# Audio tower on one core: two-part first-layer samples, weight remainders in the convolutions' tail, and another order at attention's entry

**Trace summary.** How to read it: one execution, slowest core, us unless ns; L and a number is a source line. 1 busy time by engine, 2 the same in 40 slices (tenths; PEclk the granted TensorE clock), 3 DMA queues, 4 the chain that set the end, 5 groups by cost and what they waited for, 6 DMA issues and landing times. The chain is left out here.

```text
span 571.8 us, 11633 instructions
## 1 busy us (share of the span) xinstructions
PE 535.3 (94%) x4089; PEld 485.1 (85%) x4089; DVE 333.6 (58%) x744; ACT 283.4 (50%) x428; POOL 290.0 (51%) x344
## 2 busy tenths in 40 slices
PE   4888999999999999999999999784999999999997
PEld 3677898989889898898899999584578889999997
DVE  3767777777768686777544344339269856222112
ACT  1455666576766667676644445465155534211211
POOL 3563657585857566666343344317915500044444
PEclk9988999999999999999999999988799999999999
DMA  6300000000000000000052000030000011500001
GB/s 160 94 0 1 3 0 0 0 0 0 0 0 0 0 0 0 0 0 1 1 220 113 2 1 1 2 125 1 0 1 2 1 47 39 222 1 1 1 0 42
DMA packets 6295, 15.46 MB, mean 27 GB/s; under 512 B 1360, under 2 KB 4975, under 8 KB 5496
## 3 DMA queue, kind: packets, MB, share of 16 engines
q1 hardware_dynamic: 6264, 15.03, 7.7%
HBM read 13.83 MB, written 1.20 MB: 26 GB/s over the span
## 5 line engine op out<-in xcount | busy, mean ns | idle before, releaser
L579 PE MATMUL ps<-shared,x 128*128 128x128 f32 (+1 forms) x792 | 128.8, 312 | 0.6 <-ACT x L910 0.6
L903 ACT ACTIVATE sq<-ps 128x512 f32<-128x512 f32 (+3 forms) x107 | 60.0, 561 | 132.2 <-PE ps L589 75.2
L579 PEld LDWEIGHTS ps<-shared,x 128*128 128x128 f32 x792 | 110.8, 192 | 10.6 <-issue 4.3
L1076 POOL TENSOR_TENSOR rstd<-vare,neg_half 128x4 f32<-128x4 f32 (+3 forms) x107 | 105.7, 988 | 9.7 <-POOL vare L1073 2.6
L1225 DVE TENSOR_REDUCE var<-sq 128x4 f32<-128x512 f32 (+3 forms) x107 | 67.8, 634 | 48.8 <-ACT sq L903 48.5
L579 PE MATMUL ps<-shared,early 128*128 128x128 f32 x672 | 93.3, 281 | 2.0 <-ACT early L910 2.0
L1073 POOL TENSOR_TENSOR vare<-var,eps 128x4 f32<-128x4 f32 (+3 forms) x107 | 21.7, 202 | 142.8 <-DVE var L1225 142.8
L579 PEld LDWEIGHTS ps<-shared,early 128*128 128x128 f32 x672 | 83.7, 193 | 5.1 <-ACT early L910 2.7
L1068 POOL TENSOR_TENSOR rstd<-vare,neg_half 128x10 f32<-128x10 f32 x40 | 78.2, 1957 | 9.0 <-DVE vare L1189 7.1
L1232 DVE TENSOR_TENSOR yn<-ps,rstd 128x512 f32<-128x512 f32 (+3 forms) x107 | 68.2, 638 | 11.6 <-POOL rstd L1076 11.5
L910 ACT ACTIVATE x<-ps,col 128x512 f32<-128x512 f32 (+3 forms) x96 | 71.2, 741 | 6.6 <-PE ps L624 6.6
(11 more groups left out here) (189 smaller groups left out, 940.8 us busy)
## 6 DMA issues: line engine op xcount, KB each, us to landing
x<-gate_table SPq DMA_DIRECT2D x1, 3072.0 KB, 10.9
shared<-in_down SPq DMA_DIRECT2D x1, 1728.0 KB, 6.8
wg_a<-in_gate SPq DMA_DIRECT2D x1, 1152.0 KB, 5.0
wg_b<-in_gate SPq DMA_DIRECT2D x1, 1152.0 KB, 8.7
wu_a<-in_up SPq DMA_DIRECT2D x1, 1152.0 KB, 11.0
wu_b<-in_up SPq DMA_DIRECT2D x1, 1152.0 KB, 13.3
shared<-in_x SPq DMA_DIRECT2D x2, 450.0 KB, 7.1
shared<-in_conv_w SPq DMA_DIRECT2D x1, 640.0 KB, 8.9
```

Of the source, the lines that this page charges most:

```text
L579: return nc.tensor.matmul(prod[g.bank][:, P * t:P * (t + wide)], src[:, P * frame:P * frame + P], cw[:, base + block:base + block + wide, ...
L903: nc.scalar.activation(sq[:, g.par, 0:g.tiles * P], prod[g.bank][:, 0:g.tiles * P], ACT.Square, scale=P ** -0.5).then_inc(sq_done, 1)
L1076: pool.tensor_tensor(rstd[:, g.par, 0:t], vare[:, g.par, 0:t], neg_half[:, 0:t], ALU.pow).then_inc(rstd_done, 1)
```

**Old kernel.**

| what | value |
|---|---|
| median of 3 runs | 572.39 us |
| the profiled execution: time, span | 573.65 us, 571.8 us |
| granted TensorE clock, mean | 0.982 |
| TensorE busy | 535.3 us (94%) |
| VectorE, ScalarE, GpSimd busy | 333.6, 283.4, 290.0 us |
| TensorE busy, 100 to 300 us (conv loop) | 199.2 of 200 us |
| TensorE busy, 300 to 350 us (first part of the tail) | 49.76 of 50 us |
| GpSimd busy, 310 to 320 us | 3.62 of 10 us |
| TensorE busy, 365 to 370 us and 370 to 375 us | 3.16 and 3.79 of 5 us, clock 1.00 and 0.72 |
| TensorE busy and clock, 390 to 395 us | 2.31 of 5 us, clock 1.00 |
| 395 to 400 us | 0.00 of 5 us, clock 0.61 |
| 400 to 405 us | 4.52 of 5 us, clock 0.50 |
| 405 to 410 us | 5.00 of 5 us, clock 0.87 |
| one query product's pass, 128x384 f32 (L744, L745) | 0.64 us from 400.48 on, 0.32 us from about 406 on |
| four bf16 turns of samples (L556) | from 202.72 us, the next product starts at 202.95 |
| four f32 turns of 128x128 (L624) | from 201.28 us, the next product starts at 201.71 |

**Reference program.**

```python
h = x[:, None, :]                                  # 64 clips x 4000 samples
for w, g, b, s in zip(conv_ws, ln_gs, ln_bs, strides):   # layer 0: 10 taps, stride 5; then 3 3 3 3 2 2 taps, stride 2
    h = conv1d(h, w, s)                            # 128 channels
    h = gelu(layernorm_over_channels(h) * g + b)   # exact gelu
h = layernorm(h) @ proj_w + proj_b                 # 64 clips x 12 frames x 192
h = h + attention(layernorm(h))                    # 12 heads of 16
h = h + ffn(layernorm(h))                          # 8 experts, top 2, a shared expert, a sigmoid gate
```

**Modification.**

- Layer 0: a sample and a weight are an fp32r value and its remainder instead of three bf16 terms; three products in 30 rows per frame, four frames to a turn. A batch of 8 frames is two f32 turns of 120 rows and four fp32r products of 256 columns, against four bf16 turns and two bf16 products of 512 columns. The split of a chunk has 3 steps instead of 5. The eight frames of a batch lie in the ring in the order SPOT.
- The rounding (ScalarE, and for the upper rows VectorE) and the subtractions (GpSimd, and for the lower rows VectorE) of the experts' weights are cut into pieces that stand between the tail's groups, from number 84 on, instead of after the tail and at attention's entry. The buffers in x2 change places.
- TensorE has four more filler matmuls ahead of each of the last two groups.
- Attention's entry: GpSimd writes the ones of vext before the token statistics. VectorE normalizes the first four token tiles between the statistics of the tiles 5 and 6, and the second four after its first copy of turned tokens. ScalarE loads the table of Exp ahead of attention.

```diff
+SPOT = [0, 4, 2, 6, 1, 5, 3, 7]
-SPLIT_STEPS = 5
-CONSTS = 5
+SPLIT_STEPS = 3
+CONSTS = 4
+QUAD = 4
+TERM = 3 * TAPS0
+TROWS = QUAD * TERM
-PIECES = 2
-PIECE = HC * P // PIECES
+SHARE = HC * P
+AT_X2 = 2 * SHARE
+HIGH_AT, HIGH_PIECES = 84, 4
+REST_HIGH_AT, REST_PIECES = 92, 2
+LOW_AT = 85
+TOP_AT = (84, 86, 88, 90)
+REST_LOW_AT = 93
...
-                for k in range(BATCH_T // 2):
-                    last = nc.tensor.transpose(term_ps[:, P * k:P * k + P],
-                                               terms[:, t0 + 2 * k:t0 + 2 * k + 2, :].rearrange("p t k -> p (t k)"), id_b[:, :])
+                for k in range(2):
+                    frames = terms[:, t0 + QUAD * k:t0 + QUAD * (k + 1), :].rearrange("p t k -> p (t k)").bitcast(F32)
+                    last = nc.tensor.transpose(term_ps[:, P * k:P * k + P], frames, id_f[:, :])
...
-                nc.tensor.matmul(c0_ps[:, 0, :], w0_stack[0:64, :], termsT[0:64, :], start=True, stop=True)
-                nc.tensor.matmul(c0_ps[:, 1, :], w0_stack[64:128, :], termsT[64:128, :],
-                                 start=True, stop=True).then_inc(conv0_done, 1)
+                for k in range(QUAD):
+                    at = 2 * P * (k // 2)
+                    last = nc.tensor.matmul(c0_ps[:, k % 2, at:at + 2 * P], w0_quad[0:TROWS, k, :],
+                                            termsT[0:TROWS, :], start=True, stop=True)
+                last.then_inc(conv0_done, 1)
...
+                if g.n >= GROUPS - 2:
+                    keep_clock(4, 7)
                 multiply(g)
...
+                if 0 <= g.n - HIGH_AT < 2 * HIGH_PIECES:
+                    high_piece(g.n - HIGH_AT)
+                if 0 <= g.n - REST_HIGH_AT < 2 * REST_PIECES:
+                    rest_high_piece(g.n - REST_HIGH_AT)
...
-            act.wait_ge(conv_done, GROUPS)
-            act.wait_ge(ffn_in, 64)
-            for k in range(2):
-                for p in range(PIECES):
-                    w = slice(PIECE * p, PIECE * (p + 1))
-                    nc.scalar.activation(gu_high[k][:, w], gu_raw[k][0][:, w], ACT.Copy).then_inc(high_made, 1)
...
-            low, high = slice(E - P, 2 * (E - P)), slice(0, E - P)
-            for rows in (low, high):
-                for k in range(2):
-                    for p in range(PIECES):
-                        w = slice(PIECE * p, PIECE * (p + 1))
-                        nc.scalar.activation(rest_high[low, k, w] if rows is low else gu_rest[k][high, w],
-                                             gu_raw[k][1][rows, w], ACT.Copy).then_inc(rest_high_made, 1)
+            nc.scalar.activation(table_warm[:, :], neg_half[:, 0:1], ACT.Exp)
...
-            pool.memset(terms[:, :, :], 0.0).then_inc(consts, 1)
...
+            def low_piece(j):
+
+                if j == 0:
+                    pool.wait_ge(ffn_in, 64)
+                pool.wait_ge(high_made, j + 1)
+                k, w = piece(j, HIGH_PIECES)
+                pool.tensor_tensor(gu_low[k][:, w], gu_raw[k][0][:, w], gu_high[k][:, w], ALU.subtract).then_inc(low_made, 1)
             for g in [group(ITERS - 1, NS - 1)] + TAIL:
                 rstd_group(g)
+                if 0 <= g.n - LOW_AT < 2 * HIGH_PIECES:
+                    low_piece(g.n - LOW_AT)
...
+            pool.memset(vext, 1.0).then_inc(v_ones, 1)
             for t in range(2):
                 rstd_tokens(2 + t, ln_stats, 2 * t + 2, TT, 4 * t, 4 * t + 4)
-            pool.memset(vext, 1.0).then_inc(v_ones, 1)
-
-
-            pool.wait_ge(tok_rstd, 4)
-            pool.wait_ge(v_ones, 1)
-            for rest in range(2):
-                if rest == 1:
-                    pool.wait_ge(low_made, 2 * PIECES)
-                for k in range(2):
-                    for p in range(PIECES):
-                        w = slice(PIECE * p, PIECE * (p + 1))
-                        if rest == 0:
-                            low = slice(E - P, 2 * (E - P))
-                            pool.wait_ge(rest_high_made, PIECES * k + p + 1)
-                            pool.tensor_tensor(gu_rest[k][low, w], gu_raw[k][1][low, w], rest_high[low, k, w],
-                                               ALU.subtract).then_inc(low_made, 1)
-                        else:
-                            pool.wait_ge(high_made, PIECES * k + p + 1)
-                            pool.tensor_tensor(gu_low[k][:, w], gu_raw[k][0][:, w], gu_high[k][:, w],
-                                               ALU.subtract).then_inc(low_made, 1)
...
-                nc.vector.tensor_copy(termsT[:, :], term_ps[:, 0:512]).then_inc(terms_copied, 1)
+                nc.vector.tensor_copy(termsT[0:TROWS, :], term_ps).then_inc(terms_copied, 1)
...
-                        made = nc.vector.tensor_copy(section(0, 3), again(xs, 3))
-                    elif step == 2:
-                        made = nc.vector.tensor_tensor(xrest[:, some, :], xs[:, some, :], t[:, :, 0:TAPS0], ALU.subtract)
-                    elif step == 3:
-                        made = nc.vector.tensor_copy(section(3, 2), again(xrest, 2))
+                        made = nc.vector.tensor_copy(t[:, :, 0:2 * TAPS0].rearrange("p t (s k) -> p t s k", k=TAPS0),
+                                                     xs[:, some, :].unsqueeze(2).to_broadcast([P, n, 2, TAPS0]))
                     else:
-                        made = nc.vector.tensor_tensor(t[:, :, 5 * TAPS0:6 * TAPS0], xrest[:, some, :],
-                                                       t[:, :, 3 * TAPS0:4 * TAPS0], ALU.subtract)
+                        made = nc.vector.tensor_tensor(t[:, :, 2 * TAPS0:3 * TAPS0], xs[:, some, :], t[:, :, 0:TAPS0], ALU.subtract)
...
+                if g.n in TOP_AT:
+                    round_top(TOP_AT.index(g.n))
+                if 0 <= g.n - REST_LOW_AT < 2 * REST_PIECES:
+                    rest_low_piece(g.n - REST_LOW_AT)
...
                 for a in range(4 * t, 4 * t + 4):
+                    if a == 6:
+                        norm_tokens(0, 0, h1)
                     dve.wait_ge(h1_ready, a // 2 + 1)
...
-            norm_tokens(0, 0, h1)
-            norm_tokens(0, 1, h1)
             dve.wait_ge(att_in, ATT_LOADS * 16)
             copy_tokens(0, 0, 2)
+            norm_tokens(0, 1, h1)
```

More of the change, by code:

```diff
@@ L254, with last_reader @@
 GROUPS = BEFORE_TAIL + len(TAIL)
+def last_reader(frame):
+    return max(g.n for g in TAIL if g.layer == 3 and 2 * g.out + 1 < frame)
+FREE_LOW, FREE_MID = last_reader(AT_X2 // P), last_reader(2 * AT_X2 // P)
 FLN_BANK = [GROUPS % BANKS, (GROUPS + 1) % BANKS]
@@ L274, in back, with audio_tower @@
                       out=g.out - STEP2 if g.layer == 2 else g.out)
-def audio_tower(nc: bass.Bass, x, conv_w, w0_rows, pick_term, diagonal, shift, columns, ident, ident_b, proj, proj_b, wq, wk, wv, wo,
+def audio_tower(nc: bass.Bass, x, conv_w, w0_rows, pick_term, diagonal, shift, columns, ident, proj, proj_b, wq, wk, wv, wo,
                 router, gate, up, down, token_rows, rank, out):
@@ L295, in audio_tower @@
         w0rest = sb("w0rest", [P, P])
-        w0term = sb("w0term", [P, 3, P], BF16)
-        w0_stack = sb("w0_stack", [P, P], BF16)
-        pick_sb = sb("pick_sb", [P, 3])
+        w0high = sb("w0high", [P, P], F32R)
+        w0_quad = sb("w0_quad", [P, QUAD, P], F32R)
+        pick_sb = sb("pick_sb", [P, 2 + QUAD])
         w0T = sb("w0T", [P, GROW])
@@ L316, in audio_tower @@
         xs = sb("xs", [P, CHUNK, TAPS0])
-        xrest = sb("xrest", [P, CHUNK, TAPS0])
-        terms = sb("terms", [P, RING0, 64], BF16)
-        termsT = sb("termsT", [P, 512], BF16)
+        terms = sb("terms", [P, RING0, TERM], F32R)
+        termsT = sb("termsT", [P, 2 * P], F32R)
         sq = sb("sq", [P, 2, 512])
@@ L360, in audio_tower @@
         kT = x1[:, 0:3 * TOK].rearrange("p (c t) -> p c t", t=TOK)
-        att = x2[0:TT, 0:4 * HEADS * TT].rearrange("p (four h k) -> p four h k", four=4, k=TT)
+        att = x2[0:TT, AT_X2:AT_X2 + 4 * HEADS * TT].rearrange("p (four h k) -> p four h k", four=4, k=TT)
         attT = [b.rearrange("p (h k) -> p h k", k=TT)
-                for b in (x2[0:TT, 4 * HEADS * TT:5 * HEADS * TT], x3[0:TT, 0:HEADS * TT])]
-        vext = x2[0:TT, 5 * HEADS * TT:5 * HEADS * TT + NT * HEADS * 32].rearrange(
+                for b in (x2[0:TT, AT_X2 + 4 * HEADS * TT:AT_X2 + 5 * HEADS * TT], x3[0:TT, 0:HEADS * TT])]
+        vext = x2[0:TT, AT_X2 + 5 * HEADS * TT:AT_X2 + 5 * HEADS * TT + NT * HEADS * 32].rearrange(
             "p (a h d) -> p a h d", h=HEADS, d=32)
-        hidden = x2[:, 0:HIDDEN_SLOTS * TOK].rearrange("p (c t) -> p c t", t=TOK)
+        hidden = x2[:, AT_X2:AT_X2 + HIDDEN_SLOTS * TOK].rearrange("p (c t) -> p c t", t=TOK)
         gu_raw = ((wg_a, wg_b), (wu_a, wu_b))
-        gu_high = [x2_r[:, HIDDEN_SLOTS * TOK + HC * P * k:HIDDEN_SLOTS * TOK + HC * P * (k + 1)] for k in range(2)]
+        gu_high = [x2_r[:, SHARE * k:SHARE * (k + 1)] for k in range(2)]
         gu_low = [wg_a_r[:, :], wu_a_r[:, :]]
@@ L378, in audio_tower @@
```

(76 more changed lines are left out.)

16 lines of the change are left out of this document (5 added, 11 removed).

**Outcome.** New time over old: 0.9757, so faster.

The kernel after the change takes 558.3 us (median of 4 runs, 556.82 to 558.35) against 572.08 us before (4 runs, 570.58 to 572.65). The ratio is 0.9757, with a 95% interval of 0.9732 to 0.9782. Some executions of a kernel take over 1.5% more than its fastest one, at a lower mean clock, and every ratio here leaves those out. The profiled execution of after took 558.27 us, with a span of 556.5 us, against 573.65 and 571.8 us.

The account below looks back on a forecast made before the run. Two stretches decide: the conv loop, paced by TensorE's instruction starts, and attention's entry, where TensorE idled for normalizations. 572.4 + 6.5 - 0.5 - 7.8 - 2.7 + 0.5 = 568.4, with some half clock won 567.8 us; range 563.5 to 572.5.

Parts of the forecast that it names:

- the entry of attention: Attention's entry: normalizations no longer wait while GpSimd writes ones and subtracts; forecast -10.5 us to the first scores.
- price for a batch of the first layer: Conv loop: four fp32r products replace two bf16 ones, 0.48 against 0.32 us; +0.13 us a batch, +6.5 us over 50.
- The first query product 7.8 us earlier: Attention's entry: the first query product starts near 392.7 instead of 400.5 us, -7.8 us.
- 2.7 us more from the clock kept: Attention's entry: the first eight passes took 0.64 us each at half clock, later ones 0.32; keeping the clock gives -2.7 us.
- The switch of type about as dear as now: Conv loop, each first-layer batch: changing type costs about what it did before, so it adds nothing to the +0.13 us.
- Nothing else in the loop: Conv loop: TensorE is never short of work; VectorE's two dropped steps lie behind it, giving only 0.5 us at the start.
- The start -0.5 us: Start, before layer 1: the two VectorE steps dropped from each chunk give back only some 0.5 us.
- The pieces in the tail +0.5 us: Tail from group 84 on: rounding and subtracting move in, GpSimd busy 3.6 us in 10 and TensorE full; +0.5 us.
- a little of half clock won at 370 to 375: Near 370 to 375 us: some half clock may be won, taking the forecast from 568.4 to 567.8 us.

**Why the prediction missed.**

The prediction, 567.8 us in a range from 563.5 to 572.5, had the direction right and the time 9.5 us too high. Its main step, the entry of attention, came out; its price for a batch of the first layer did not, and with it the convolution loop took 5.2 us less where 6.5 us more was forecast.

The main cause of the measured outcome is the block between VectorE and GpSimd at attention's entry. Before, four normalizations of 96x192, SBUF to SBUF, took 8.14 us while GpSimd wrote ones and subtracted weights (2.62 to 2.73 us each instruction). Three of the four took 2.66 to 2.69 us and ended 0.11 to 0.12 us behind a GpSimd instruction; the one that started between two of them took 0.36 us. TensorE stood still 7.44 us and came back at clock 0.50 (1.2 GHz). After, the same four take 1.24 us, and the granted clock stays at 1.00 (2.4 GHz) through the entry. The stretch is 11.0 us shorter, of 13.8 us in all (15.3 us between the spans of the profiled executions). A single wait added to the kernel before, which holds GpSimd back until VectorE has made its first copy, and changes nothing else, made the same stretch 9.8 us shorter. That kernel took 562.16 us, a ratio of 0.9772 (0.9706 to 0.9839).

"SBUF — State Buffer" of the Trainium skill, in the section "Who interferes with whom", says that a VectorE instruction in a two-port mode contends with GpSimd for the port pair that they share, that the pair goes to whoever issues first for a whole instruction, that the other fully blocks, and that `tensor_scalar` can enter such a mode. The traces agree: 2.66 us per normalization over subtractions of 2.62 and 2.73 us, and 0.36 us for the one that started 0.10 us ahead of a subtraction. It blocks the other way round when VectorE came first (GpSimd's small addition took 1.37 us in place of 0.20 beside a VectorE subtraction of 1.36 us).

Point by point:

- *The first query product 7.8 us earlier, and 2.7 us more from the clock kept.* Right: 7.34 and 2.87 us, plus 0.83 us before the first token turn. (Eight passes of 0.32 us less are 2.6 us, not 2.7.) What the prediction left open was which part works. Moving the subtractions away from the entry but leaving the memset gained 3.1 us in that stretch. The new order without moving the subtractions gained nothing there in the one execution traced (36.4 us against 35.67): the second four normalizations then took 10.52 us beside four subtractions, and TensorE's wait moved from 7.44 us ahead of the query products to 5.94 us behind them. Either half alone leaves a GpSimd instruction beside a normalization that TensorE waits for; the two together, or the wait alone, do not.
- *A pair of bf16 products holds TensorE 0.32 us, four fp32r products 0.48, so each batch +0.13 and 50 batches +6.5 us.* This step failed. Its own terms, with the turns (0.22 against 0.23 us), even give +0.15 a batch and +7.5 us. The four products were sized well (0.46 us). The pair was not: 0.32 us is the distance from its start to the next start, and it misses what the pair cost in front of itself and behind. Taken between neighbours that the change leaves alone, the old batch cost 0.50 us. The pass of five batches went from 26.97 to 26.80 us, -0.17 instead of +0.65. Its loads of 64 rows began only with their matmuls, and so did the load of 128 rows behind them, where in the new loop each load begins ahead of its own matmul (by 0.03 and 0.11 us). That a product keeps the engine only until the next one starts does not hold for a pair on half the rows.
- *"The switch of type about as dear as now."* The 0.18 us are not the switch of type. One extra bf16 product of 128 rows and 56 columns in each batch cost 0.09 us, the same in fp32r 0.08 us. On 64 of the 128 rows they cost 0.25 and 0.33 us. That products on half the rows pay more among products on all rows is shown; that this alone makes up the pair's 0.18 us is inferred, as the old pair itself was not run on full rows.
- *Nothing else in the loop.* Two more things were in it. The first is the clock. Before, the granted clock was 0.83 over 30 to 40 us and again over 50 to 60 us; after, it is 1.00 in both. In the kernel with the old layer 0 and only the weights' pieces moved, the clock did not fall in the loop either, and the loop took 268.79 us, against 271.68 before, 266.44 after and 266.71 with the new layer 0 alone. So 2.9 of the 5.2 us go with the clock, and the other 2.35 (2.1 with layer 0 alone) with the new layer 0. Whether it falls goes with when it rose: in all five traced executions whose twelve fillers ahead of layer 1 ran at the spacing of full clock (0.13 us), it fell once or twice between 29.8 and 55 us, and in the five where they ran at that of half clock (0.21 us or more), it did not. Three of four executions with the old layer 0 were of the first kind and two of six with the new, so the clock's share is not shown to be the change's doing. One kernel can go either way: of the four executions of the one with the single wait, two had a mean clock of 0.991 and took 563.7 us, and two had 1.00 and took 558.85 and 560.59 us. The second thing is VectorE. Early in the loop TensorE waits for one of its tiles, 2.33 us before and 2.31 in that kernel whose clock did not fall, and 1.41 us with the new layer 0 alone or with the whole change. That is 0.9 of the layer's 2.35 us; nine passes of 0.17 us less are another 1.5. The new layer 0 put alone into the kernel before took 569.27 us, a ratio of 0.9931 (0.9897 to 0.9965).
- *The start -0.5 us.* The first product of layer 1 came 0.26 us later, but this is the clock too. The first batch's products started 1.47 us earlier (16.20 against 17.67 us), and the twelve fillers behind them took 2.55 us in place of 1.53. Where the fillers ran at the spacing of half clock in both, the first product of layer 1 came at 20.62 us with the old layer 0 and at 19.78 and 20.04 us with the new: -0.6 to -0.8 us, as forecast or a little more.
- *The pieces in the tail +0.5 us, a little of half clock won at 370 to 375.* Together +0.61 us, but both terms were larger. With the new layer 0 alone, without pieces or fillers, the tail took 84.27 us where the half clock at its end was absent, against 86.48 with both; so pieces and fillers cost 2.2 us (86.48 less 84.27), and the kept clock gives 1.6 back (85.87 before less 84.27). As the half clock is gone without the fillers too, what removed it stays open.

**What to carry to other kernels.**

Where VectorE works SBUF to SBUF on the critical path, hold GpSimd's long instructions off for that time: one wait on GpSimd bought here 9.8 of the 11.0 us that moving weights, buffers and statistics bought in that stretch. Price a group of TensorE instructions between neighbours that stay the same, not from its own start to the next one, and treat a product on half the rows among full ones as dearer than its columns say (0.25 to 0.33 us here for 56 columns, against 0.08 to 0.09 on full rows). A gap of TensorE is paid twice, by itself and by the half clock behind it: 7.3 and 2.9 us here. Before a gain in a loop is put down to the change, compare executions whose clock ran alike: here 5.2 us between two traces were 2.35 us between two with no fall of the clock in the loop.

**What the runs showed of the hardware.**

- The block goes both ways. VectorE's 96x192 normalization took 2.66 us beside GpSimd subtractions of 2.62 and 2.73 us, and 0.36 us where it started 0.10 us ahead of one; GpSimd's addition of 128x4 took 1.37 us beside a VectorE subtraction of 1.36 us.
- A GpSimd memset, which only writes, blocked a normalization as a subtraction did: four of them took 3.55 us beside one memset of 2.65 us, 1.24 us beside none.
- An fp32r product's load of weights (0.18 to 0.19 us) began 0.11 us ahead of its own matmul, while the matmuls ahead still ran, when both used all 128 rows, and not when it used 64: the same product cost 0.08 us on 128 rows and 0.33 us on 64. In both types the load behind a product on 64 rows began 0.12 to 0.22 us after that product's start, behind one on 128 rows 0.01 us after. "TensorE: Matmul & The Clock Gate" of the Trainium skill, in the section "The mechanism", says that a load into the background weight buffer is pulled ahead of matmuls in flight; for full rows the trace agrees, with 0.11 us ahead (207.32 and 207.43).
- A bf16 product of 56 columns among fp32r ones cost 0.012 us more than an fp32r one in its place (0.092 and 0.080 us), its shorter load (0.10 against 0.19 us) included.
- Whether the clock fell early in the loop went with when it had risen: with the twelve fillers ahead of layer 1 at 0.13 us apart it fell once or twice between 29.8 and 55 us in five executions of five, with 0.21 us or more in none of five.
